# Drains in place of VectorE's waits on its own semaphore in the GLU steps

### What does this kernel compute?

```python
def attn(x, in_W, in_b, ..., glu_W, glu_b, out_W, out_b):     # x: (2, 2048, 128)
    u = swapaxes(x @ in_W.T + in_b, 1, 2)
    ...                                                     # state space convolution, by FFT
    y = gelu(y + u * D_skip[:, None], approximate=False)
    z = einsum('oh,bhl->bol', glu_W, y) + glu_b[None, :, None]
    a, g = split(z, 2, axis=1)
    return swapaxes(a * sigmoid(g), 1, 2) @ out_W.T + out_b + x

def _ffn(xn, rw, W1, W2):
    ms = mean(xn * xn, axis=-1, keepdims=True)
    return silu((xn * rsqrt(ms + RMS_EPS) * rw) @ W1) @ W2

def ffn(x, router_w, rms_w, w1, w2, rms_w_s, w1_s, w2_s):     # 14 routed experts, 2 shared, hidden 256
    gates = softmax(xf @ router_w)
    top_v, top_i = top_k(gates, 2)
    masked = zeros_like(gates).at[arange(N)[:, None], top_i].set(top_v)
    masked = masked / (masked.sum(axis=-1, keepdims=True) + EPS)
    routed = vmap(lambda rw_, a, b: _ffn(xf, rw_, a, b))(rms_w, w1, w2)
    shared = vmap(lambda rw_, a, b: _ffn(xf, rw_, a, b))(rms_w_s, w1_s, w2_s).sum(0)
    return einsum('end,ne->nd', routed, masked) + shared

x = x + attn(layernorm(x), ...)
x = x + ffn(layernorm(x), ...)
```

### What does the change do?

`done` and `need` go. Where a chain needs an earlier result of VectorE, a drain stands, an instruction at which the engine waits until its own earlier operations are through. One drain serves the next norm operation and the next route operations, which follow it without a wait between them. The gate sum (`total`) moves up beside the position sums, the wait for `x2_ready` ahead of the statistics goes, and the last two operations change order: the second gate weight (`pos_ready`) comes ahead of the shift (`scale_ready`). All other waits and increments stay. The part cut out at the mark is changed in the same way (one-hot choice with the norm's aggregation, their sum with the two variances, scan with the seed).

```diff
@@ -775,14 +775,6 @@
 
             after, nb, cnb, wgt = [x_[:] for x_ in e14]
 
-            def done(ins):
-                steps[0] += 1
-                ins.then_inc(dve_step, 1)
-                return steps[0]
-
-            def need(step):
-                dve.wait_ge(dve_step, step)
-
             def chunk_step(c, r):
 
                 norm, routes = c < CH, 0 <= r < CH
@@ -792,106 +784,89 @@
                 if routes:
                     kr = slice(TILES * r, TILES * r + TILES)
                     dve.wait_ge(r_ps, r + 1)
-                    a = done(v.tensor_tensor(lg, bank[1][:, 0:TILES * E].rearrange("p (i e) -> p i e", e=E),
-                                             over_experts(roots[:, r, 1]), ALU.mult))
-                    need(a)
+                    v.tensor_tensor(lg, bank[1][:, 0:TILES * E].rearrange("p (i e) -> p i e", e=E),
+                                    over_experts(roots[:, r, 1]), ALU.mult)
+                    v.drain()
                     for i in range(TILES):
-                        last = v.max(best[:, i, :], lg[:, i, :])
-                    a = done(last)
+                        v.max(best[:, i, :], lg[:, i, :])
                 if norm:
                     dve.wait_ge(o_ps, c + 1)
                     v.tensor_tensor(x_sb[:, k], bank[4][:].rearrange("p (i d) -> p i d", i=TILES), x_sb[:, k],
                                     ALU.add).then_inc(x2_ready, 1)
+                v.drain()
                 if routes:
-                    need(a)
                     if r:
                         dve.wait_ge(ex_ready, r)
                     v.tensor_tensor(less[:], best[:, :, 1], best[:, :, 0], ALU.subtract)
                     v.tensor_tensor(lgm, lg, over_experts(best[:, :, 0]), ALU.subtract).then_inc(lg_ready, 1)
                     for i in range(TILES):
-                        last = v.max_index(which[:, i, :], best[:, i, :], lg[:, i, :])
-                    a = done(last)
+                        v.max_index(which[:, i, :], best[:, i, :], lg[:, i, :])
                 if norm:
-                    dve.wait_ge(x2_ready, c + 1)
                     for i in range(TILES * c, TILES * c + TILES):
-                        last = v.bn_stats(stats[:, i, :], x_sb[:, i, :])
-                    b = done(last)
+                        v.bn_stats(stats[:, i, :], x_sb[:, i, :])
+                v.drain()
...
                 if routes:
-                    need(a)
                     v.tensor_copy(seen[:, :, 0], upto[:, :, TILES]).then_inc(m_ready, 1)
                 if norm:
-                    need(b)
-                    b = done(v.scalar_tensor_tensor(out=tmp, in0=src, scalar=-0.703952253, in1=y0, op0=ALU.mult, op1=ALU.mult))
-                    need(b)
-                    b = done(v.tensor_tensor(tmp, tmp, y0, ALU.mult))
-                    need(b)
-                    b = done(v.scalar_tensor_tensor(out=y0, in0=tmp, scalar=1.68191391, in1=y0, op0=ALU.add, op1=ALU.mult))
+                    v.scalar_tensor_tensor(out=tmp, in0=src, scalar=-0.703952253, in1=y0, op0=ALU.mult, op1=ALU.mult)
+                    v.drain()
+                    v.tensor_tensor(tmp, tmp, y0, ALU.mult)
+                    v.drain()
+                    v.scalar_tensor_tensor(out=y0, in0=tmp, scalar=1.68191391, in1=y0, op0=ALU.add, op1=ALU.mult)
                 if routes:
                     dve.wait_ge(rank_ps, r + 1)
                     slot = bank[7][:, 0:TILES * E].rearrange("p (i e) -> p i e", e=E).unsqueeze(1).broadcast_to([P, 2, TILES, E])
-                    a = done(v.tensor_tensor(sel, oh, slot, ALU.mult))
-                if norm:
-                    need(b)
-                    b = done(v.tensor_tensor(tmp, src, y0, ALU.mult))
+                    v.tensor_tensor(sel, oh, slot, ALU.mult)
+                v.drain()
                 if routes:
-                    need(a)
                     with nc.allow_low_precision(reason="the sums are whole numbers"):
                         v.tensor_reduce(pos[:, :, kr], sel, AX.X, ALU.add)
+                    dve.wait_ge(ex_ready, r + 1)
+                    v.tensor_reduce(total[:], gt, AX.X, ALU.add)
                 if norm:
-                    need(b)
-                    b = done(v.tensor_tensor(tmp, tmp, y0, ALU.mult))
+                    v.tensor_tensor(tmp, src, y0, ALU.mult)
+                v.drain()
                 if routes:
-                    dve.wait_ge(ex_ready, r + 1)
-                    a = done(v.tensor_reduce(total[:], gt, AX.X, ALU.add))
+                    v.scalar_tensor_tensor(out=gsum[:], in0=total[:], scalar=1e-9, in1=e2[:], op0=ALU.mult, op1=ALU.add)
                 if norm:
-                    need(b)
-                    b = done(v.tensor_scalar(root, tmp, 0.375, -1.25, ALU.mult, ALU.add))
+                    v.tensor_tensor(tmp, tmp, y0, ALU.mult)
+                v.drain()
                 if routes:
-                    need(a)
-                    a = done(v.scalar_tensor_tensor(out=gsum[:], in0=total[:], scalar=1e-9, in1=e2[:], op0=ALU.mult, op1=ALU.add))
+                    v.tensor_scalar(gsum[:], gsum[:], 1.0, None, ALU.add)
                 if norm:
-                    need(b)
-                    b = done(v.tensor_tensor(root, root, tmp, ALU.mult))
+                    v.tensor_scalar(root, tmp, 0.375, -1.25, ALU.mult, ALU.add)
+                v.drain()
                 if routes:
-                    need(a)
-                    a = done(v.tensor_scalar(gsum[:], gsum[:], 1.0, None, ALU.add))
+                    v.reciprocal(hx[:, kr, 0, D + 1], gsum[:])
                 if norm:
-                    need(b)
-                    b = done(v.scalar_tensor_tensor(out=root, in0=root, scalar=1.875, in1=y0, op0=ALU.add, op1=ALU.mult))
+                    v.tensor_tensor(root, root, tmp, ALU.mult)
+                v.drain()
                 if routes:
-                    need(a)
-                    a = done(v.reciprocal(hx[:, kr, 0, D + 1], gsum[:]))
+                    v.tensor_tensor(hx[:, kr, 1, D + 1], hx[:, kr, 0, D + 1], e2[:], ALU.mult).then_inc(pos_ready, 1)
                 if norm:
-                    need(b)
+                    v.scalar_tensor_tensor(out=root, in0=root, scalar=1.875, in1=y0, op0=ALU.add, op1=ALU.mult)
+                    v.drain()
                     v.scalar_tensor_tensor(out=shift[:, c], in0=mv[:, k, 0], scalar=-1.0, in1=root[:, 0],
                                            op0=ALU.mult, op1=ALU.mult).then_inc(scale_ready, 1)
-                if routes:
-                    need(a)
-                    v.tensor_tensor(hx[:, kr, 1, D + 1], hx[:, kr, 0, D + 1], e2[:], ALU.mult).then_inc(pos_ready, 1)
```

More of the change, by code:

```diff
@@ L819, in chunk_step @@
+                v.drain()
                 if routes:
-                    need(a)
                     chosen = which[:, :, 0:2].rearrange("p i k -> p k i").unsqueeze(3).broadcast_to([P, 2, TILES, E])
-                    a = done(v.tensor_tensor(oh, iota_e.unsqueeze(1).unsqueeze(1).broadcast_to([P, 2, TILES, E]), chosen,
-                                             ALU.is_equal))
+                    v.tensor_tensor(oh, iota_e.unsqueeze(1).unsqueeze(1).broadcast_to([P, 2, TILES, E]), chosen, ALU.is_equal)
@@ L824, in chunk_step @@
                 if norm:
-                    need(b)
                     for i in range(TILES * c, TILES * c + TILES):
-                        last = v.bn_aggr(mv[:, i, :], stats[:, i, :])
-                    b = done(last)
+                        v.bn_aggr(mv[:, i, :], stats[:, i, :])
+                v.drain()
                 if routes:
-                    need(a)
-                    a = done(v.tensor_tensor(seen[:, :, 1:TILES + 1].rearrange("p e i -> p i e"), oh[:, 0], oh[:, 1], ALU.add))
+                    v.tensor_tensor(seen[:, :, 1:TILES + 1].rearrange("p e i -> p i e"), oh[:, 0], oh[:, 1], ALU.add)
@@ L832, in chunk_step @@
                 if norm:
-                    need(b)
                     v.tensor_scalar(vars2[:, c, 1], mv[:, k, 1], LN_EPS, None, ALU.add)
-                    b = done(v.tensor_scalar(vars2[:, c, 0], mv[:, k, 1], 1.0 + RMS_EPS, RMS_EPS * LN_EPS, ALU.mult, ALU.add))
+                    v.tensor_scalar(vars2[:, c, 0], mv[:, k, 1], 1.0 + RMS_EPS, RMS_EPS * LN_EPS, ALU.mult, ALU.add)
+                v.drain()
                 if routes:
-                    need(a)
-                    a = done(v.tensor_tensor_scan(upto.rearrange("p e i -> p (e i)"), first.rearrange("p e i -> p (e i)"),
-                                                  seen.rearrange("p e i -> p (e i)"), 0.0, ALU.mult, ALU.add))
+                    v.tensor_tensor_scan(upto.rearrange("p e i -> p (e i)"), first.rearrange("p e i -> p (e i)"),
+                                         seen.rearrange("p e i -> p (e i)"), 0.0, ALU.mult, ALU.add)
@@ L840, in chunk_step @@
                 if norm:
-                    need(b)
```

(5 more changed lines are left out.)

### What does the profiler show before the change?

One profiled execution on the slowest core, in us unless ns is written; L12 is line 12 of the kernel. 1 busy time (PEld: TensorE's weight loads), 2 busy tenths in 40 slices (PEclk: granted clock), 3 DMA queues, 4 the chain that ended last, 5 costly groups with the idle time before them and its releaser, 6 DMA issues.

```text
span 376.5 us, 9129 instructions
## 1 busy us (share of the span) xinstructions
PE 266.9 (71%) x2806; PEld 242.8 (64%) x2806; DVE 233.2 (62%) x855; ACT 175.4 (47%) x361; POOL 175.4 (47%) x232
## 2 busy tenths in 40 slices
PE   1863755743788666868666968679999999999300
PEld 0863654632664544766555968668999999999300
DVE  6999973999033766475775687315555555555355
ACT  2458461499962965446644222333444434445100
POOL 2786000000460057557677760017777776777600
PEclk9996696685998989878988799989999999999855
DMA  6780045779940011111111112133233333333099
GB/s 158 209 360 0 2 132 158 199 208 274 333 112 0 2 35 51 39 48 42 50 53 50 58 36 60 43 85 92 82 100 101 86 97 91 109 96 94 14 366 302
DMA packets 54576, 41.66 MB, mean 111 GB/s; under 512 B 6248, under 2 KB 50941, under 8 KB 54033
## 3 DMA queue, kind: packets, MB, share of 16 engines
q1 hardware_dynamic: 47552, 29.77, 27.8%
q0 software_dynamic: 4544, 8.47, 6.9%
q10 hardware_dynamic: 2448, 3.03, 2.4%
HBM read 29.14 MB, written 13.02 MB: 112 GB/s over the span
## 4 chain that ended last, share of the span: by engine, by line
PE 40%; DVE 22%; ACT 14%; issue 11%; DMA 5%; SPq 4%; POOL 2%; DVEq 1%; POOLq 0%; ACTq 0%
PE bank L1552 8%; PE bank L1563 7%; ACT x_sb L1097 3%; ACT area L1154 3%; PE bank L1303 3%; PE bank L1530 2%; DVE u L692 2%; PE bank L1543 2%; PE bank L1523 2%; PE bank L1476 2%; ACT s_bd L1109 2%; PE bank L1291 2%; SPq L427 2%; DVE stats L643 2%; SPq L428 2%
## 5 line engine op out<-in xcount | busy, mean ns | idle before, releaser
L582 POOL DMA_INDIRECT y_dram<-area,ybi x78 | 77.3, 992 | 54.9 <-DVE area L976 33.1
L576 POOL DMA_INDIRECT xs_dram<-area x64 | 64.2, 1002 | 48.0 <-issue 41.2
L959 DVE COPY v<-v 128x512 f32 x84 | 39.6, 472 | 31.4 <-issue 31.3
L1552 PE MATMUL bank<-xn,v 128*128 128x128 f32 x320 | 43.4, 280 | 0.0
L1563 PE MATMUL bank<-v,xn 128*128 128x128 f32 x312 | 41.2, 275 | 0.0
L1552 PEld LDWEIGHTS bank<-xn,v 128*128 128x128 f32 x320 | 39.7, 195 | 0.5
L1563 PEld LDWEIGHTS bank<-v,xn 128*128 128x128 f32 x312 | 38.0, 192 | 0.0
L1232 ACT ACTIVATE xn<-bank 128x512 f32<-128x512 f32 x40 | 23.9, 597 | 19.7 <-PE bank L1552 19.5
L1227 ACT COPY xn<-bank 128x256 f32<-128x256 f32 x41 | 15.2, 371 | 32.0 <-PE bank L1543 32.0
L1463 PE MATMUL bank<-v 128*128 128x128 f32 x160 | 24.2, 301 | 0.0
L1154 ACT ACTIVATE area<-x_sb,shift,tbuf 128x128 f32<-128x128 f32 x32 | 13.2, 484 | 19.2 <-DVE shift L890 19.2
(11 more groups left out here) (287 smaller groups left out, 641.2 us busy)
## 6 DMA issues: line engine op xcount, KB each, us to landing
area<-kp_dram SPq DMA_DIRECT2D x12, 512.0 KB, 6.7
area<-xs_dram SPq DMA_DIRECT2D x84, 65.0 KB
x_sb<-in_L_attn_x SPq DMA_DIRECT2D x4, 512.0 KB, 8.4
area<-ab_dram SPq DMA_DIRECT2D x2, 1024.0 KB, 6.3
xn<-ab_dram SPq DMA_DIRECT2D x2, 1024.0 KB, 11.1
xn<-kp_dram SPq DMA_DIRECT2D x4, 512.0 KB, 6.3
area<-y_dram SPq DMA_DIRECT2D x4, 512.0 KB, 8.0
area<-y_dram ACTq DMA_DIRECT2D x4, 512.0 KB, 8.3
```

The costliest lines, as they stand in the source:

```text
L576: pool.indirect_dma_start(out=xs_dram.ap(), out_offset=bass.IndirectOffsetOnAxis(ap=pos[:, k, i:i + 1], axis=0), in_=hx[:, i, k, :], in_of ...
L582: pool.indirect_dma_start(out=y_dram.ap(), out_offset=bass.IndirectOffsetOnAxis(ap=ybi[:, z:z + 1].bitcast(U32), axis=0), in_=yb[:, z, :], ...
L959: v.tensor_copy(wc[:, z % STEP], v1_flat.rearrange("p (w m) -> p w m", w=2)[:, :, bass.ds(r, HID)]).then_inc(wc_ready, 1)
L1552: last = mm(bank[2 + p % 2][:, HID * j + P * c:HID * j + P * c + P], wc[:, (2 * p + j) % STEP, 1, P * c:P * c + P], xsT[:, p % 3, P * j:P ...
```

### How long did it take before?

| | |
|---|---|
| median of 3 runs | 381.7 us (376.36 to 382.11) |
| profiled execution | 378.24 us, span 376.5 us |
| granted TensorE clock, mean | 0.882 of full speed |
| PE busy | 266.9 us (71%), 2806 instructions |
| DVE busy | 233.2 us (62%), 855 instructions |
| ACT busy | 175.4 us (47%) |
| POOL busy | 175.4 us (47%) |
| chain that ended last | PE 40%, DVE 22%, ACT 14%, issue 11%, DMA 5% |

### Did it help?

The changed kernel takes 386.09 us (median of 10 runs, 384.42 to 390.17), the kernel before 378.51 us (median of 10, 374.07 to 382.36): 7.6 us or 2.0% more by the medians. In a second set the changed kernel took 384.73 us (median of 4) against 378.31 us of before (median of 13): ratio 1.0192, interval 1.0098 to 1.0285; ten more executions of before, taken with it, have a median of 379.04 us. So the loss is 5.7 to 7.6 us by the medians, where the prediction had 1.8 us. (It forecast 383 us because it started from 381.7 us, the median of the first three runs, which is high for the kernel before.)

What follows compares the result with a forecast made beforehand. VectorE, TensorE and ScalarE were taken to alternate on the path through the GLU steps. Seven steps at +0.25 us gave +1.8 us on 381.7 us: 383 us, between 376.5 and 388.5 us.

Steps and rivals of the forecast that it cites:

- the tail decides: In the GLU steps, of VectorE's work only the stretch from `sel` to the shift lies on the path; +0.1 to +0.6 us each.
- its sum: VectorE's operations from `sel` to the shift: 0.27, 0.52, four pairs of 0.25, and 0.17, making 1.96 us plus six unpriced drains.
- the discount on that sum: Between `sel` and the shift, drains freeing VectorE slightly before an operation's recorded end would take some time back; no separate size.
- +0.25 us a step: Likeliest delay in each of the seven GLU steps with both halves, within +0.1 to +0.6 us; +1.8 us in all.
- the first step's pure norm chain: In the first GLU step, norm operations at 0.20 us a link; the change may save some tenths of a microsecond.
- strongest way to the other side: On VectorE, a drain lets the next operation go 0.10 us after the last start; a pair takes 0.18 us, kernel about 378 us.
- the middle costs nothing: In the GLU steps ahead of the rank product, drains cost or give nothing, up to VectorE's 2.71 us idle time.

### Why was the prediction right or wrong?

- **Main cause.** The change makes two chains wait for one another. Before, a norm operation waited only for the norm operation ahead of it, and a route operation was issued in the gap: a link took 0.20 us, whether or not a route operation stood between, and the first norm operation of the tail started 0.19 us behind `sel`, the route operation that takes in the ranks. Now that first operation starts 0.64 us behind `sel`, since it waits for the drain behind `sel` and is issued behind two sums. Behind a common drain the norm operation starts 0.08 us after its partner, lasts 0.17 us, and the next pair starts 0.07 us behind its end: 0.31 us. The tail of a step, from the rank product's arrival to the shift that ScalarE's normalisation waits for, grew from 1.45 to 2.29 us, seven times, and it lies on the chain of waits. With the tail alone changed the kernel took 382.58 us against 376.68 us of before: 5.9 us more (ratio 1.0264, interval 1.01 to 1.0429), where the whole change cost 7.6 us in one set of runs and 5.7 or 6.4 us in the other, by which set of before it is measured against. With the same pairs and order behind semaphore waits in place of drains the tail took 2.05 us and the kernel 381.29 us: 0.60 us of the tail's growth is the paired order, 0.24 us the drains.

- **Right: the tail decides, and its sum.** The prediction added the tail up link by link: 1.96 us and the price of six drains, against 1.49 us before. The tail measured 2.29 us, so that by this sum six drains cost 0.33 us. By that sum alone seven steps would have been 3.3 us slower plus the drains, 5.6 us in all.

- **Wrong: the discount on that sum.** The prediction then wrote that a drain which frees the engine slightly before the operation's recorded end would take some back, and went on with +0.25 us a step, 1.8 us in all. No row bore that out. Measured is +0.84 us a step. In the first step, which has no routes, so that only drain and semaphore differ, the next operation starts 0.07 us behind the recorded end with the drain and 0.03 us with the semaphore. The term of +0.25 us a step, too small by a factor of more than three, is the main error. The same pair of figures takes away the saving that the prediction gave the first step's pure norm chain, and its strongest way to the other side, by which a drain lets the next operation start 0.10 us after the last start: it is 0.24 us, and the first step became longer, from 6.15 to 6.74 us. That the forecast of 383 us lies near the measured 386.09 us is luck: the 1.8 us were added to 381.7 us, the median of three runs, 3.2 us above the median of ten.

- **Wrong: the middle costs nothing.** The prediction read 2.71 us of idle time between the middle of one step (ahead of the rank product) and the ranks, and took it for all steps. The middle, from the residual add's end to the copy of the counts, grew from 2.7 to 3.6 us or more, and in the seventh and eighth step of before VectorE had only 0.31 and 0.78 us of idle time ahead of the ranks, because TensorE no longer turns new tokens there. The chain of waits through the seventh step shows it (start us, us, what). The kernel before, traced once more, from the middle's end to the normalisation:

```profile
186.88 0.24 DVE u L838
187.11 0.06 DVE tbuf L842
187.18 0.17 DVE u L845
...
187.38 0.46 PE bank L1450 x2
...
189.43 0.09 DVE area L887
189.52 0.12 DVE shift L890
...
189.66 1.65 ACT area L1154 x4
```

and the changed kernel's second trace:

```profile
189.61 0.07 issue
189.68 0.30 DVE u L822
189.98 0.06 DVEq L826
190.05 0.07 issue
190.12 0.19 DVE u L828
...
190.36 0.46 PE bank L1425 x2
...
192.89 0.17 DVE area L864
193.06 0.07 DVEq L867
193.13 0.07 issue
193.20 0.17 DVE shift L868
...
193.40 1.66 ACT area L1129 x4
```

  In both, the copy of the counts releases TensorE's rank product, so the middle is on the path. (These pieces are what each operation adds to the chain. The operations themselves overlapped before: by the timeline the scan started at 186.79 us and the copy at 187.15 us, 0.36 us apart, and now the two starts are 0.44 us apart.) DVEq is the drain, and "issue" 0.07 us goes by before the next operation starts. The middle of this step took 2.74 us and now takes 3.56 us, with five drains in it. At the full clock this step grew from 10.19 to 11.86 us, of which the tail is 0.8 us and the middle 0.8 us.

- **The account of the steps.** Between second traces of both kernels the steps, up to the last `sel`, grew by 7.86 us, from 91.02 to 98.88 us. Seven tails make 5.7 us (16.0 against 10.4 us), the first step 0.6 us, the middle of the seventh step 0.8 us: 7.1 us. What is left is two parts that nearly cancel. The eighth and the last step together grew by 1.7 us more than the tail, with a middle longer by 1.4 us in the eighth and TensorE's granted clock at 0.50 in both, against 0.84 and 0.79. The second to the sixth step grew by 0.9 us less than their five tails, the sixth above all, which became 0.4 us shorter although its tail grew.

- **What stays open: the clock.** In two traces of before the granted clock in the steps was 0.89 and 0.91, in two of the changed kernel 0.79 and 0.81, and TensorE was busy for 63 to 64 us and 69 to 71 us with the same matmuls. Single steps swing by a microsecond and more between traces of one kernel: the sixth took 11.45 us at 0.89 and 12.90 us at 0.87 in two traces of before, and 14.05 us at 0.75 and 12.46 us at 0.86 in two of the changed kernel. Whether longer waits for VectorE lower the clock was not shown. That the loss doesn't need it is: at a granted clock of 1.00 in both kernels the second step grew from 8.64 to 9.53 us, the fifth from 11.46 to 12.47 us and the seventh from 10.19 to 11.86 us. In the second step, also at 1.00, the middle alone cost nothing (8.65 us).

- **What stays open: the halves in microseconds.** With the middle alone changed the kernel took 380.61 us, 3.9 us more than before by the medians (ratio 1.0182, interval 0.9984 to 1.0381), and its steps grew by 3.8 us, part of it at a lower clock. With the tail alone they grew by 6.2 us. The two halves together are more than the whole change (7.86 us between second traces), so how much of the loss belongs to the middle is not settled. That the tail costs is shown; that it makes 5.7 us of the loss is an account from the traces. The gate sum's move ahead of the norm operation (0.11 us of the tail) and the order within a pair were not run alone.

- **A page beside it.** The Trainium skill, page "VectorE: DVE Perf Modes", section "The DRAIN you can't avoid", says that the next VectorE operation does not start until the pipe is empty, that one which is not held starts earlier, and that in a run of eight copies the semaphores cost nothing extra. The trace agrees with the second: independent operations of 0.17 us start 0.08 us apart. For these small operations it differs from the third: with a wait on the semaphore the next one follows 0.20 us after a start, not 0.08 us. The measurement decides.

### What carries over to other kernels?

Where two dependent chains share an engine, each waiting only for its own last link, one chain's operations can fit into the other's gaps, as they did here at 0.20 us a link. One barrier for both makes each link as long as the pair and the barrier, here 0.31 us. Before such a change, add up the dependent links on the path, keep the sum that comes out, and put no unmeasured gain against it. Read the idle time behind a stretch in every step before calling the stretch free: here it was 2.71 us in one step and 0.31 us in another.

### What was not expected of the hardware?

- Between these small operations a drain on VectorE costs more than a wait on its own semaphore: 0.07 us against 0.03 us from one operation's recorded end to the start of the next.
- In both traces of the changed kernel the middle is long in the same steps (3.87, 3.82 and 3.98 us in the second to fourth, then 3.58, 3.78, 3.57 and 4.09 us; in the second trace within 0.02 us of that). One of the stretches is a pause of 0.28 or 0.43 us ahead of the scan at line 822, which the trace gives to "issue", in the second and the sixth step. The kernels with drains in one half only also pause, 0.44 us in their second step, each ahead of another operation; in the two traces of before and in that with semaphore waits the trace lists no such pause in the steps. The same work takes different times at different places of the program, and in the same way in both traces of the changed kernel; what makes it wait is not shown.
